# Attention's negated row maxima by three tensor_reduce operations instead of a reduction, a multiplication and a fused subtraction

## The edit

The maxima over the pieces are reduced twice, once as they are and once negated by the reduction itself, the second straight into fp32r. The low part is a third reduction, which adds the two and negates the sum. The multiplication by -1 and the fused multiply-and-subtract are gone; the second reduction waits for nothing before it. `row_max` and `neg_max_parts` become one array of three rows.

```diff
--- before.py
+++ after.py
@@ -828,8 +828,7 @@
         zf = sb("z_inverse", [P, 2, CH], f32)
         ot = sb("attn_out", [P, 2, CH], f32)
         mx = sb("piece_max", [P, 2, QUAD, TPC, CPB], f32)
-        m4 = sb("row_max", [P, 2, QUAD, TPC], f32)
-        mneg = sb("neg_max_parts", [P, 2, 2, QUAD, TPC], f32r)
+        mparts = sb("max_and_neg_parts", [P, 2, 3, QUAD, TPC], f32r)
         mrow = sb("neg_max_turned", [P, 2, DH], f32)
         xrow = sb("xn_tile", [P, D], f32)
         place = sb("row_index", [P, 2], i32)
@@ -992,20 +991,20 @@
 
                         done = own * CPB + c + 1
                         dve.wait_ge(s_used, own * NS + n + 1)
-                        nc.vector.tensor_reduce(m4[:, s, :, :], mx[:, s, :, :, 0:c + 1], AX, ALU.max)\
+                        pieces = mx[:, s, :, :, 0:c + 1]
+                        nc.vector.tensor_reduce(mparts[:, s, 0, :, :].bitcast(f32), pieces, AX, ALU.max)\
                             .then_inc(m4_done, 1)
-
+                        nc.vector.tensor_reduce(mparts[:, s, 1, :, :], pieces, AX, ALU.max, negate=True)\
+                            .then_inc(m_hi, 1)
                         dve.wait_ge(m4_done, done)
-                        top = m4[:, s, :, :]
-                        high, low = mneg[:, s, 0, :, :], mneg[:, s, 1, :, :]
-                        nc.vector.tensor_scalar(high, top, -1.0, None, ALU.mult).then_inc(m_hi, 1)
                         dve.wait_ge(m_hi, done)
-                        nc.vector.scalar_tensor_tensor(out=low, in0=top, scalar=-1.0, in1=high.bitcast(f32),
-                                                       op0=ALU.mult, op1=ALU.subtract).then_inc(m_lo, 1)
+                        nc.vector.tensor_reduce(mparts[:, s, 2, :, :].bitcast(f32),
+                                                mparts[:, s, 0:2, :, :].bitcast(f32).rearrange("p j h t -> p h t j"),
+                                                AX, ALU.add, negate=True).then_inc(m_lo, 1)
 
                         reached(dve, m_in[s], (own * 2 + c // 2) * 128)
                         dve.wait_ge(m_lo, done)
-                        nc.vector.transpose(mrow[:, s, :], mneg[:, s, :, :, :].bitcast(f32)
+                        nc.vector.transpose(mrow[:, s, :], mparts[:, s, 1:3, :, :].bitcast(f32)
                                             .rearrange("p j h t -> p (j h t)")).then_inc(m_turned, 1)
                     elif kind == "R":
                         if k == 0:
```

## The program it belongs to

```python
xn = _layernorm(x, axis=-1)                       # x: 4 x 2048 x 512, float32
q, k, v = ...                                     # 16 heads of 32, q and k rotated
scores = jnp.einsum('bhqd,bhkd->bhqk', q, k) / np.sqrt(HEAD_DIM)
scores = jnp.where(causal[None, None], scores, -jnp.inf)
attn = jax.nn.softmax(scores, axis=-1)            # its row maxima are what the change computes
o = jnp.einsum('bhqk,bhkd->bhqd', attn, v)
s = o @ W_out
g = _silu(ffn(xn))
return x + s * g
```

## The kernel as it stood

| what | value |
|---|---|
| median of 3 runs | 4678.68 us (4675.37 to 4686.99) |
| profiled execution: time, span | 4673.47 us, 4671.8 us |
| TensorE matmul busy | 4406.6 us (94%) |
| VectorE / ScalarE / GpSimd busy | 2911.7 / 2420.9 / 2402.1 us |
| granted TensorE clock, mean of the span | 0.969 |
| L1076, matmul of the scores for the maxima | 2560 of 413 ns, idle before them 66.5 us |
| L988, reduction of a pair of score banks | 1280 of 1060 ns, idle before them 690.8 us |

### Its profile

One profiled execution on the slowest core, in us unless ns is written; L12 is line 12 of the kernel. 1 busy time (PEld: TensorE's weight loads), 2 busy tenths in 40 slices (PEclk: granted clock), 3 DMA queues, 4 the chain that ended last, 5 costly groups with the idle time before them and its releaser, 6 DMA issues. The chain is left out here.

```text
span 4671.8 us, 91701 instructions
## 1 busy us (share of the span) xinstructions
PE 4406.6 (94%) x27420; PEld 2907.2 (62%) x27420; DVE 2911.7 (62%) x3996; ACT 2420.9 (52%) x4767; POOL 2402.1 (51%) x2520
## 2 busy tenths in 40 slices
PE   7999977999999999999999999979999999999898
PEld 5777753444444444444444444459999999999633
DVE  4555547666666676766666666536666666666555
ACT  2222221555555555555555565556666666666411
POOL 2333343777777777777777777731111111111354
PEclk9999996999999999999999999989999999999999
DMA  4555555223333133332333332147777777777798
GB/s 179 182 184 185 188 178 108 67 73 94 91 98 80 49 98 95 91 87 61 84 94 89 90 77 63 40 157 234 235 236 235 237 234 233 234 235 235 239 325 286
DMA packets 365122, 710.13 MB, mean 152 GB/s; under 512 B 37456, under 2 KB 70352, under 8 KB 358480
## 3 DMA queue, kind: packets, MB, share of 16 engines
q1 hardware_dynamic: 292544, 529.74, 38.5%
q0 software_dynamic: 26880, 88.10, 5.7%
q10 hardware_dynamic: 45456, 89.14, 5.1%
HBM read 495.05 MB, written 210.76 MB: 151 GB/s over the span
## 5 line engine op out<-in xcount | busy, mean ns | idle before, releaser
L1047 ACT ACTIVATE attend_probsT<-attend_t_psum 128x512 f32<-128x512 f32 (+3 forms) x2560 | 1295.3, 533 | 1042.7 <-PE attend_t_psum L1100 953.3
L988 DVE TENSOR_REDUCE attend_piece_max<-attend_s_psum 128x2 f32<-128x1024 f32 (+3 forms) x1280 | 1315.2, 1060 | 690.8 <-PE attend_s_psum L1076 687.6
L937 POOL TENSOR_TENSOR attend_prob_sums<-attend_probsT 128x512 f32<-128x512 f32 (+1 forms) x1024 | 1210.1, 1210 | 528.6 <-ACT attend_probsT L1047 527.8
L1100 PE MATMUL attend_t_psum<-attend_operands_q_rows,attend_operands_k_rows 98*128 98x512 f32 (+3 forms) x2560 | 1077.4, 422 | 6.3 <-ACT attend_probsT L1047 6.1
L1076 PE MATMUL attend_s_psum<-attend_operands_k_rows,attend_operands_q_rows 96*128 96x512 f32 (+3 forms) x2560 | 962.8, 413 | 66.5 <-DVE attend_piece_max L988 64.1
L1244 POOL TENSOR_TENSOR experts_hidden_part<-experts_hidden,experts_hidden_part 128x256 fp32r<-128x256 f32 x288 | 235.4, 817 | 1075.6 <-ACT experts_hidden_part L1286 1075.6
L1100 PEld LDWEIGHTS attend_t_psum<-attend_operands_q_rows,attend_operands_k_rows 98*128 98x128 f32 x2560 | 503.2, 197 | 373.4 <-ACT attend_probsT L1047 245.4
L1222 DVE TENSOR_TENSOR experts_weights_part<-experts_raw,experts_weights_part 128x512 fp32r<-128x512 f32 x876 | 629.8, 751 | 159.3 <-ACT experts_weights_part L1217 142.3
L1110 PE MATMUL attend_o_psum<-attend_probsT,attend_operands_v_blocks 128*32 128x512 f32 (+3 forms) x5120 | 610.6, 550 | 0.5
L1076 PEld LDWEIGHTS attend_s_psum<-attend_operands_k_rows,attend_operands_q_rows 96*128 96x128 f32 x2560 | 508.3, 202 | 116.1 <-DVE attend_piece_max L988 93.9
L1217 ACT ACTIVATE experts_weights_part<-experts_raw 128x512 fp32r<-128x512 f32 x876 | 506.2, 618 | 21.4 <-DMA experts_raw<-in_wg 20.4
(11 more groups left out here) (134 smaller groups left out, 4311.2 us busy)
## 6 DMA issues: line engine op xcount, KB each, us to landing
experts_raw<-in_wg SPq DMA_DIRECT2D x73, 1024.0 KB, 5.2
experts_raw<-in_wu SPq DMA_DIRECT2D x73, 1024.0 KB, 5.2
experts_raw<-in_wd SPq DMA_DIRECT2D x73, 1024.0 KB, 6.2
attend_operands_k_rows<-kT_parts SPq DMA_DIRECT2D x48, 1024.0 KB
attend_operands_q_rows<-qT_parts SPq DMA_DIRECT2D x192, 256.0 KB, 5.1
experts_x_rows<-sorted_rows SPq DMA_DIRECT2D x73, 512.0 KB, 7.5
expert_rows<-experts_y_rows ACTq DMA_DIRECT2D x72, 512.0 KB, 7.7
qT_parts<-project_rotated_part SPq DMA_DIRECT2D x128, 256.0 KB
```

The source lines that it names most:

```text
L937: nc.gpsimd.tensor_tensor(dst, first, pt[:, b % PR, 0:w], ALU.add).then_inc(added, 1)
L988: nc.vector.tensor_reduce(mx[:, s, 2 * hp:2 * hp + 2, t, piece], s_ps[n % SU][:, :, 0:w], AX, ALU.max).then_inc(s_used, 1)
L1047: nc.scalar.activation(pt[:, i % PR, 0:w], t_ps[i % TR][:, 0:w], ACT.Exp, scale=SCALE)\
L1100: nc.tensor.matmul(dst[:, 0:CH - off], kt[par][0:KM, k, kb * P:(kb + 1) * P], qt[c][0:KM, k, off:CH], start=not diag, stop=True, skip_grou ...
```

## Forecast, written ahead of the run

TensorE was taken to set attention's pace. Removing 64.1 us of its stops and about 30 us of slow matmuls, 94 us less a few returning as other waits, gave 4,585 us, range 4,562 to 4,622 us.

## Timing with the edit

Run time went down by 2.3%.

The kernel after takes 4573.36 us in the median (4565.86 to 4573.88) against 4680.81 us before (the median now of four runs): a ratio of 0.9766, 95% interval 0.9749 to 0.9783, or 107 us less.

What follows compares the result with a forecast made beforehand.

Steps and rivals of the forecast that it cites:

- What bounds the kernel there: Attention, 730 to 3050 us: TensorE sets the pace, stopping only where VectorE fails to empty a pair of score banks in time.
- the reductions are not held: Negated high and low parts of row maxima: the added reductions, of the kind of L995 (197 ns), never show the hold.
- the multiplication is what costs: Multiplication by -1 (L1001) in the row-maxima chain: held beside GpSimd's additions, 5.58 us in one case, 93.2 us summed.
- The way to the other side: Row-maxima chain: any small VectorE operation meeting GpSimd's additions is held, reductions too; time stays at 4,680 us; same 0.04.
- TensorE's stops: Attention: TensorE's waits for the score reductions, 64.1 us in 18 stops, all taken away.
- the slow matmuls: Matmuls after each stop, 0.63 us instead of 0.40 us: 1.1 to 2.5 us for each of about 15 stops, say 30 us.
- the few that it saw come back as other waits: Attention: of the 94 us gained, a few us return as other waits.
- Held until GpSimd pauses: Multiplication by -1 beside four GpSimd additions: looks held until GpSimd pauses, both ending within 0.03 us of each other.

## Afterwards

### Why the prediction was right in its sum and wrong about which operation counts

The main cause of the 107 us: in 15 of the 16 iterations of attention, once in each, a tiny VectorE operation on 128x16 numbers was held behind GpSimd's additions of exponentials for about 5.4 us beyond its 0.17 us. The score reductions queued behind it, both pairs of score banks stayed full, TensorE stopped for 4.2 us and then ran at half its clock. Putting a VectorE delay of 5.48 us into the changed kernel at the end of each iteration's third chunk brought back 4685.22 us, the old time (4679.47 us in that session); cutting GpSimd's additions in the old kernel to a quarter of their width, with the rest of these sums left out, brought 4674.76 us down to 4599.56 us. The first shows that the delay is enough for the whole size, the second that GpSimd's additions set its length.

**What bounds the kernel there: right.** The prediction read TensorE as the pace of attention, stopped only by full score banks. Its waits for VectorE's score reductions fell from 70.5 to 4.8 us, and TensorE is now busy for 1598.34 of the 1600 us from 1100 to 2700 us.

**That the reductions are not held: right.** The prediction took this from the existing reduction, 197 ns in the mean. All 192 reductions of the changed chain took at most 0.22 us, and a reduction of 5.48 us, added to the changed kernel as a delay, took the same 5.48 us at all 16 places, at one of them beside a run of GpSimd additions of 4.94 us. This agrees with the Trainium skill, "SBUF — State Buffer", section "Who interferes with whom", by which a tensor_reduce never contends with GpSimd on this chip.

**That the multiplication is what costs, and the fused subtraction only goes along: wrong.** This step failed. The prediction laid the whole hold to the form of the multiplication and gave the subtraction no price. The trace of the kernel before has both (shortest, median and longest in ns):

```profile
L1001 DVE TENSOR_SCALAR attend_neg_max_parts<-attend_row_max x64: 174/175/5600, 740.2 to 3006.9; 128x16 fp32r<-128x16 f32 x64
L1003 DVE SCALAR_TENSOR_TENSOR attend_neg_max_parts<-attend_row_max,attend_neg_max_parts x64: 174/176/1235, 740.4 to 3007.1; 128x16 fp32r<-128x16 f32 x64
```

The subtraction's holds of about 1.2 us stand mostly at the ends of first chunks, where TensorE lost at most 0.28 us each. The end of the first iteration's third chunk shows it alone: there the multiplication began 0.10 us ahead of GpSimd's run and passed, and the subtraction was held.

```profile
796.11 0.17 DVE L1001 TENSOR_SCALAR attend_neg_max_parts<-attend_row_max 128x16 fp32r<-128x16 f32 x1
796.21 4.98 POOL L937 TENSOR_TENSOR attend_prob_sums<-attend_probsT 128x512 f32<-128x512 f32 x4 [0.79 <-ACT attend_probsT L1047]
796.32 1.20 DVE L1003 SCALAR_TENSOR_TENSOR attend_neg_max_parts<-attend_row_max,attend_neg_max_parts 128x16 fp32r<-128x16 f32 x1
```

With the multiplication alone replaced the kernel took 4676.09 us (ratio 0.9988), and the subtraction was held for 5.34 us in its place. With the subtraction alone replaced it took 4676.06 us (ratio 0.9994), and the multiplication was held for 5.57 us. The two stand in line for the same thing: while the first waits, GpSimd's run passes, so the second looks free. The Trainium skill, "SBUF — State Buffer", section "Who interferes with whom", says that a VectorE operation with two inputs in SBUF contends with a GpSimd operation that reads SBUF; the 5.34 us agree. The sum came out because the change removed both operations, not because the reason was complete.

**The way to the other side: half of it was true.** The prediction feared that any small VectorE operation meeting the additions is held, and that the time then stays at 4680 us. That is so for the subtraction, and not for a reduction. Had the change kept either old operation, it would have ended at 4676 us.

**The sizes.** The prediction put 64 us on TensorE's stops and about 30 us on the slow matmuls behind them. These 94 us taken from 4678.68 us are already its 4585 us, so the few that it saw come back as other waits were given no size. Measured between the two profiled executions: 66.4 us of idle time and 33.4 us of matmul time, 99.8 us, and no new wait that took any of it back. The median came to 4573.36 us, 12 us lower than predicted; of these 12 us the two terms make up 6, and the rest is the spread between executions, as the medians differ by 107 us. The slow matmuls were the least certain term, worked out from 2.93 us behind one stop; there the half clock lasted about 4.4 us. The stop of 4.24 us itself is right, though the row that the prediction names for it shows the weight load's 4.55 us.

**"Held until GpSimd pauses": too strong.** With the additions cut to 128 columns the multiplication got in ahead of the end of their run: it ended at 1492.87, the run at 1494.07. The subtraction of the first iteration, shown above, ended at 797.52, and the additions of 512 columns beside it ran on to 801.19. At the 15 ends of third chunks where the multiplication of the kernel before began during GpSimd's output multiplication, it was held through the four additions that follow to their end. What decides at which boundary between two GpSimd operations VectorE gets its turn is left open.

### What to carry to other kernels

An operation of VectorE that is far over its usual time in some calls and ends together with a run of GpSimd may be waiting for GpSimd, as it was here: compare its minimum with its maximum (0.17 and 5.60 us), not only its mean. Before replacing it, ask of every operation behind it in the same chain whether it would be held in its place; here either of two alone kept the time at 4676 us, and only the chain of reductions was free. Judge such a hold by TensorE's stop and by the half-clock time behind it, which here was half as much again.

### What the runs showed of the hardware that was not expected

- With a VectorE delay of 2.81 us added to the changed kernel, TensorE stopped for 1.33 us (and for 0.15 us just behind) in each iteration, 1.08 us in the first. After 12 of these 16 places the granted clock fell to 0.50 (1.2 GHz), and the whole kernel's matmul time was 36.1 us longer than without the delay. The stops of about 4.2 us of the old kernel cost 33.4 us. The clock's price here did not follow the length of the stop. With GpSimd's additions made narrow, stops of about 0.75 us were left in 13 iterations; after two of them the clock fell to 0.50 for 3.4 us, and its mean from 1100 to 2700 us was 1.00.
- A VectorE operation can wait through several GpSimd operations in a row: the multiplication waited 5.58 us through the rest of one and four more, each of about 1.24 us.
